# Attention heads written out, with private buffers for bias, raw weights and Q weights

### Which function is being tuned?

```python
q = layernorm(x) @ Wq                  # (2, 512, 1024) @ (1024, 4096)
k = ctx @ Wk;  v = ctx @ Wv
score = einsum("bqhd,bkhd->bhqk", q, k) * dh ** -0.5 + position_bias
score = where(mask, score, -inf)
probs = where(mask, softmax(score), 0)
x = x + tanh(g_xattn) * (einsum("bhqk,bkhd->bqhd", probs, v) @ Wo)
# then: x + tanh(g_ffn) * ffn(layernorm(x)): router, top 8 of 256 slots, softmax,
# mix of values, uncertainty gate
```

### Which lines change?

- Bias rows have eight slots instead of four, and each slot is refilled for the next head once its score tile is done.
- V's raw weights get a buffer of their own, and K's and Q's raw weights no longer share with others; K and Q weights of head g+3 are requested at the end of head g, and V's of head g+2 in head g.
- Q's split weights alternate between two buffers. The splits of K and Q for head g+2 stand behind the output copies of head g; before, those for g+1 stood between the score tiles of head g.
- The last third of a head's K/Q copies (kq part 2) moves from the end of a head to the beginning of the next, behind score tile 0 on VectorE.
- All 32 heads are written out on all engines.
- The operands of the sweep's first four steps are requested in head 30, ahead of its output stores; before, in head 31. There is a small reordering of ScalarE's steps in the second sweep.

```diff
-    bias_n = at("bias_n", part(VV, 4, 3), [P, 4, KW])
-    probs_n = at("probs_n", BIAS, [P, QT, TK])
+    bias_n = at("bias_n", (VV[0] + 3 * KB, 6 * KB), [P, T, KW])
+    probs_n = at("probs_n", part(BIAS, 1, 6), [P, QT, TK])
+    raw_n = {"k": raw[:, 0, :], "q": raw[:, 1, :], "v": at("raw_v", part(HIDE, 0, 4), [P, D])[:, :]}
+    wq_n = [w["q"], at("wq_odd", WO, [P, 2, D], F32R)]
...
+        def run_tight(head):
+
+            for g in range(H):
+                head(g, g == 0, g == H - 1)
+
+        def split_into(m, h):
+            return wq_n[h % 2] if m == "q" else w[m]
...
-                    sp.dma_start(bias_n[:, t % 4, :], bias_t[bass.ds(g * QT + (b * H * QT + qt), 1), :, bass.ds(window_key[b], KW)]
-                                 .rearrange("a p k -> p (a k)")).then_inc(bias_in[t % 4], DMA)
-
-                def next_bias(g, t):
-
-                    when(score_sb, T * g + t - 3)
-                    load_bias(g if t < T else g + 1, t % T)
+                    sp.dma_start(bias_n[:, t, :], bias_t[b * H * QT + g * QT + qt, :, bass.ds(window_key[b], KW)]).then_inc(bias_in[t], DMA)
+
+                def load_weight_n(m, h):
+
+                    if 0 < h < H:
+                        when(weight_lo[m], h)
+                    if h < H:
+                        sp.dma_start(raw_n[m].rearrange("p (c n) -> p c n", n=DH), w_dram[m][:, :, h * DH:(h + 1) * DH]).then_inc(weight_in[m], DMA)
 
                 def store_oT(g, b):
                     when(oT_lo, 2 * g + b + 1)
-                    sp.dma_start(oT_dram[bass.ds(g * (2 * B) + 2 * b, 2), :, :].rearrange("f p x -> p f x"),
+                    sp.dma_start(oT_dram[g * (2 * B) + 2 * b:g * (2 * B) + 2 * b + 2, :, :].rearrange("f p x -> p f x"),
                                  oT_n[:, b, :, :, :].bitcast(F32).rearrange("p f l x -> p f (l x)")).then_inc(oT_out, DMA)
 
-                def head(g, last):
-                    if not last:
-                        when(weight_lo["v"], g + 1)
-                        load_weight("k", g + 1)
-                        when(weight_lo["q"], g + 1)
-                        load_weight("q", g + 1)
+                def head(g, first, last):
+                    if last:
+                        load_ffn()
                     else:
-                        load_ffn()
+                        for t in range(T):
+                            when(score_sb, T * g + t + 1)
+                            load_bias(g + 1, t)
+                    if first:
+                        load_weight_n("k", 2)
+                        load_weight_n("q", 2)
+                    load_weight_n("v", g + 2)
+                    if g == H - 2:
+                        when(oT_out, 2 * DMA * g)
                         for k in range(4):
                             load_wo(k)
-                        when(oT_out, 2 * DMA * (H - 1))
-                        for k in range(4):
                             load_oT(k)
-                    next_bias(g, 4)
-                    next_bias(g, 5)
-                    if not last:
-                        when(weight_lo["k"], g + 2)
-                        load_weight("v", g + 1)
-                    next_bias(g, 6)
-                    next_bias(g, 7)
-                    if not last:
-                        for t in range(T, T + 4):
-                            next_bias(g, t)
                     for b in range(B):
                         store_oT(g, b)
+                    load_weight_n("k", g + 3)
+                    load_weight_n("q", g + 3)
...
-                load_weight("q", 0)
-                when(weight_lo["k"], 1)
-                load_weight("v", 0)
+                load_weight_n("q", 0)
+                load_weight_n("v", 0)
                 for b in range(B):
                     sp.dma_start(mask_n[:, b * QT:(b + 1) * QT, :], mask_t[b][:, :, bass.ds(window_key[b], KW)]).then_inc(mask_load, DMA)
-                for t in range(4):
+                load_weight_n("k", 1)
+                when(start_lo, 14)
+                for t in range(T):
                     load_bias(0, t)
-                head(0, False)
-                with sp.Fori(0, TURNS) as turn:
-                    for u in range(HEADS_PER_TURN):
-                        head(turn * HEADS_PER_TURN + (1 + u), False)
-                head(H - 1, True)
+                load_weight_n("q", 1)
+                load_weight_n("v", 1)
+                run_tight(head)
...
+                when(weight_lo["k"], H)
+                when(weight_lo["q"], H)
...
+                def weight_n(m, h):
+                    if h < H:
+                        dve.wait_ge(weight_hi[m], h + 1)
+                        into = split_into(m, h)
+                        less(into[:, LO, :], raw_n[m], into[:, HI, :]).then_inc(weight_lo[m], 1)
+
                 def head(g, first, last):
                     for t in range(T):
                         score(g, t)
-                        if not last and t == 1:
-                            weight("k", g + 1)
-                        if not last and t == 3:
-                            weight("q", g + 1)
+                        if t == 0:
+                            kq(g, 2)
+                        if first and t == 1:
+                            weight_n("k", 1)
                         if last and t in (2, 4, 6):
                             split_wo(t // 2 - 1)
                         if t == 5:
                             share_p(g, 0)
                     share_p(g, 1)
+                    if first:
+                        weight_n("q", 1)
 
                     def fill(n):
                         if last:
                     v_all(g)
                     for n in range(TT):
                         pT_tile(g, n)
-                    if not last:
-                        weight("v", g + 1)
+                    weight_n("v", g + 1)
                     fill(1)
                     if not last:
                         kq(g + 1, 1)
                     out_n(g, 0)
                     out_n(g, 1)
+                    weight_n("k", g + 2)
+                    weight_n("q", g + 2)
...
+                def weight_n(m, h):
+                    if h < H:
+                        act.wait_ge(weight_in[m], DMA * (h + 1))
+                        if m == "v" and h:
+                            act.wait_ge(v_ps, h)
+                        if m == "k" and h:
+                            act.wait_ge(kq_ps, 3 * h - 2)
+                        if m == "q" and h > 1:
+                            act.wait_ge(kq_ps, 3 * h - 3)
+                        copy(split_into(m, h)[:, HI, :], raw_n[m]).then_inc(weight_hi[m], 1)
+
                 def head(g, first, last):
-                    if not last:
-                        weight("k", g + 1, (kq_ps, 3 * g + 1))
+                    kq(g, 2)
                     for t in range(T):
                         exp(g, t)
-                        if t == 2 and not last:
-                            weight("q", g + 1, (kq_ps, 3 * g + 3))
+                        if first and t == 0:
+                            weight_n("k", 1)
                         if last and t in (1, 3, 5):
                             split_wo(t // 2)
                     vT_all(g)
+                    if first:
+                        weight_n("q", 1)
 
                     def fill(n):
                         if last:
                     v_all(g)
                     for n in range(TT):
                         pT_tile(g, n)
-                    if not last:
-                        weight("v", g + 1, (v_ps, g + 1))
+                    weight_n("v", g + 1)
                     fill(1)
                     if not last:
                         kq(g + 1, 1)
                     out_n(g, 0)
                     out_n(g, 1)
+                    weight_n("k", g + 2)
+                    weight_n("q", g + 2)
```

More of the change, by code:

```diff
@@ L324, in program @@
         weight_lo = {m: sem("weight_lo_" + m) for m in "qkvo"}
-        bias_in = [sem(f"bias_in{i}") for i in range(4)]
+        bias_in = [sem(f"bias_in{i}") for i in range(T)]
         bias_masked = sem("bias_masked")
@@ L521, in program @@
         marks = {mode: {} for mode in (TIGHT, PAIRED, GENERAL)}
-        n_mark = {n: i + 1 for i, n in enumerate(("std0", "rk", "router", "slots", "values", "query0", "std1", "query1",
+        n_mark = {n: i + 1 for i, n in enumerate(("rk", "router", "slots", "std0", "values", "query0", "std1", "query1",
                                                   "std2", "query2", "logvar", "sig", "gate"))}
@@ L762, in load_ffn @@
                 when(kq_ps, 3 * H)
+                when(weight_lo["k"], H)
+                when(weight_lo["q"], H)
                 sp.dma_start(wu_in[:, :, :], ffn_Wu1.rearrange("(p t) d -> p t d", p=P)).then_inc(f_load["wu"], DMA)
                 sp.dma_start(wq_in[:, :], ffn_Wq).then_inc(f_load["wq"], DMA)
-                when(weight_lo["v"], H)
```

(45 more changed lines are left out.)

### What does the profiler show before the change?

How to read it: one execution, slowest core, us unless ns; L and a number is a source line. 1 busy time by engine, 2 the same in 40 slices (tenths; PEclk the granted TensorE clock), 3 DMA queues, 4 the chain that set the end, 5 groups by cost and what they waited for, 6 DMA issues and landing times.

```text
span 1498.3 us, 21482 instructions
## 1 busy us (share of the span) xinstructions
PE 1337.8 (89%) x6831; PEld 1130.1 (75%) x6831; DVE 702.3 (47%) x1450; ACT 551.0 (37%) x1146; POOL 192.5 (13%) x280
## 2 busy tenths in 40 slices
PE   3799998989898989898989898948999989999977
PEld 2687787778777877787778777837888867788865
DVE  7654454445444544454455445514222266455445
ACT  3343443344334433443344334414111133353422
POOL 0121121112111211121112111200000005002020
PEclk9999999999999999999999999977999999999986
DMA  7233443443344334433443344373555557466622
GB/s 240 58 98 115 135 118 92 118 136 110 92 118 139 107 92 118 138 108 92 126 136 102 92 132 131 102 230 137 191 193 196 189 170 282 159 223 235 226 76 114
DMA packets 194753, 212.21 MB, mean 142 GB/s; under 512 B 13554, under 2 KB 145652, under 8 KB 194548
## 3 DMA queue, kind: packets, MB, share of 16 engines
q1 hardware_dynamic: 194676, 211.35, 45.5%
HBM read 173.56 MB, written 37.75 MB: 141 GB/s over the span
## 4 chain that ended last, share of the span: by engine, by line
PE 67%; DMA 10%; issue 7%; DVE 7%; ACT 6%; SPq 2%; DVEq 1%; ACTq 0%
PE proj_ps L1781 23%; DMA raw<-in_L_xattn_Wk_dram 9%; PE turn_ps L2262 9%; PE score_ps L2262 8%; PE head_ps L2180 3%; PE turn_ps L1781 3%; PE score_ps L1772 3%; PE proj_ps L2262 3%; PE turn_ps L1767 2%; PE out_ps L2180 2%; PE score_ps L1767 2%; ACT wk L2566 2%; ACT wq L2566 2%; PE out_ps L2262 1%; PE head_ps L2262 1%
## 5 line engine op out<-in xcount | busy, mean ns | idle before, releaser
L1781 PE MATMUL proj_ps<-xnT_p,wq 128*128 128x512 f32 x1536 | 362.7, 392 | 1.4 <-DVE xnT_p L987 1.4
L1781 PEld LDWEIGHTS proj_ps<-xnT_p,wq 128*128 128x128 f32 x1536 | 286.0, 188 | 60.8 <-DVE xnT_p L987 1.8
L904 POOL TENSOR_TENSOR bias_n<-bias_n,hide_n 128x192 f32<-128x192 f32 x256 | 148.9, 596 | 864.3 <-DMA bias_n<-in_fside_Bx32xSxS_dram 812.4
L987 DVE TENSOR_TENSOR wo_n<-wo_in,wo_n 128x1024 fp32r<-128x1024 f32 x96 | 126.4, 1318 | 244.1 <-ACT wo_n L2566 243.9
L1772 PE MATMUL score_ps<-kT_n,qT_p 128*128 128x192 f32 x768 | 136.8, 289 | 100.9 <-DVE row L1352 100.9
L1772 PEld LDWEIGHTS score_ps<-kT_n,qT_p 128*128 128x128 f32 x768 | 123.5, 199 | 129.8 <-DVE row L1352 127.3
L2566 ACT ACTIVATE wo_n<-wo_in 128x1024 fp32r<-128x1024 f32 x96 | 101.7, 1059 | 278.3 <-PE out_ps L2262 140.5
L1781 PE MATMUL turn_ps<-ctxT_n,wv 128*128 128x384 f32 x768 | 189.6, 357 | 0.0
L2842 ACT ACTIVATE probs_n<-probs_n,row 128x192 f32<-128x192 f32 x256 | 114.8, 449 | 130.6 <-DVE row L1352 130.4
L988 DVE SCALAR_TENSOR_TENSOR qT_p<-proj_ps,qT_p 128x512 fp32r<-128x512 f32 x64 | 44.3, 692 | 250.6 <-ACT qT_p L2566 250.6
L2262 PE MATMUL turn_ps<-wo_n,oT_in 128*128 128x512 f32 x576 | 150.3, 396 | 0.0
(11 more groups left out here) (227 smaller groups left out, 1451.7 us busy)
## 6 DMA issues: line engine op xcount, KB each, us to landing
wo_in<-in_L_xattn_Wo_dram SPq DMA_DIRECT2D x96, 512.0 KB, 4.3
oT_dram<-oT_n SPq DMA_DIRECT2D x64, 512.0 KB, 3.2
bias_n<-in_fside_Bx32xSxS_dram SPq DMA_DIRECT2D x256, 96.0 KB, 2.2
raw<-in_L_xattn_Wk_dram SPq DMA_DIRECT2D x32, 512.0 KB, 5.4
raw<-in_L_xattn_Wq_dram SPq DMA_DIRECT2D x32, 512.0 KB, 6.6
raw<-in_L_xattn_Wv_dram SPq DMA_DIRECT2D x32, 512.0 KB, 4.2
oT_in<-oT_dram SPq DMA_DIRECT2D x32, 512.0 KB, 4.0
oT_in<-oT_dram SPq DMA_DIRECT2D x64, 256.0 KB, 2.7
```

What stands on the lines that cost most here:

```text
L904: nc.gpsimd.tensor_tensor(bias_n[:, n % 4, :], bias_n[:, n % 4, :], hide_n[:, n, :], ALU.add).then_inc(bias_masked, 1)
L987: return V.tensor_tensor(dst, src, hi.bitcast(F32), ALU.subtract)
L1781: return pe.matmul(dst[:, 0:cols.stop - cols.start], w[m][:, a, c * DH:(c + 1) * DH], src[:, b, c, cols], start=(n == 0), stop=(n == 3 * N ...
```

### How long did it take before?

| what | value |
|---|---|
| median of 3 runs | 1502.6 us |
| the profiled execution, its own time | 1500.49 us |
| its span | 1498.3 us |
| TensorE products busy | 1337.8 us (89%) |
| VectorE busy | 702.3 us (47%) |
| ScalarE busy | 551.0 us (37%) |
| GpSimd busy | 192.5 us (13%) |
| mean granted TensorE clock | 0.961 of full |
| DMA mean rate | 142 GB/s |

### What was predicted before the run?

TensorE's own work, plus waits between its products, was taken to bound the head stage. 1502.6 - 94 - 1.4 - 26 = 1381, plus 1 us for leftover waits, gave 1382 us, range 1368 to 1400.

### What happened to the run time?

Change in run time: -9.4%.

The changed kernel took 1361.8 us (median of four runs, 1361.1 to 1366.6) against 1504.3 us for the kernel before in its four runs: a ratio of 0.9061, 95% interval 0.9031 to 0.9090.

A forecast was written before the change was run, and what follows sets the result against it.

The forecast's parts named there:

- this place and this cause: Head stage: TensorE waits 78.7 us in 55 waits for VectorE's softmax step, queued with K and Q splits behind freshly landed weights.
- The 30 middle heads: Heads 1 to 30: 892.5 us, 29.75 each, become 798 us at 26.6 each, a gain of 94 us.
- the gapless head of 26.6: Head 0: its 28.06 us without its one wait of 1.44 is 26.6 us of gapless work at full clock.
- The turns of the loop: Middle heads: turns of the five-head loop stall VectorE up to 4.2 us; writing heads out removes them, within the 94 us.
- VectorE's six unexplained stalls: Head stage: VectorE stalls six times, up to 4.2 us, for nothing the profile shows; taken as six loop turns.
- The fear that written-out code is fetched too slowly: All heads: each pays a 4.2 us stall and as much in clock, 35 us a head, near 1620 us; slower 0.02.
- Bias slots: Head stage: eight slots, with bias rows arriving a head ahead, listed among the changes that remove the waits.
- The last head: Last head: 49.8 us becomes 24 with operands fetched in head 30 and bias already there, a gain of 26 us.
- The sweeps: Sweeps: already straight code at 313.7 busy us in 320, so they stay as they are.
- Head 0 and the ends: Head 0 loses its one wait, a gain of 1.4 us; no term for start or end.
- the forecast's 121 us: Whole kernel: gains of 94, 1.4 and 26 us, less 1 us added for leftover waits.

### Why was the prediction right in its mechanism and too small in its sum?

**Main cause.** The K and Q weight splits had stood in the queues of VectorE and ScalarE among the softmax steps of the score tiles, waiting for weights requested only just before; each score step behind them came late, and TensorE, which bounds the head stage, waited. Moving the splits behind the output copies and the loads a head ahead is worth 107 of the 142.5 us: with the splits alone back among the score tiles the kernel took 1426.3 us, with their loads late as well 1469.0, against 1361.8. The forecast named this place and this cause. Both of these kernels kept the second buffer for Q's split weights and the moved K/Q copies, whose own share was not measured. The Trainium skill (page "TensorE: Matmul & The Clock Gate", section "Architectural detail: the array is 16× 32×32, not 1× 128×128") calls the queues of ScalarE and VectorE strictly first in, first out; the trace agrees: with raw weights there in time, a score step whose inputs were ready still stood behind a 1.22 us split and its 0.67 us wait.

**The 30 middle heads: forecast -94 us, measured -110.2 (892.5 to 782.3).** This term was mis-sized, and it is the largest miss. The forecast took head 0 of the kernel before, 28.06 us, less the one wait of 1.44 us that the profile printed, as the gapless head of 26.6. A gapless head is 26.08 us. The score stage of that head 0, with the next product behind it:

```profile
65.54 0.47 PE L1772 MATMUL score_ps<-kT_n,qT_p 128*128 128x192 f32 x3
...
66.52 0.58 PE L1772 MATMUL score_ps<-kT_n,qT_p 128*128 128x192 f32 x3
...
67.49 0.47 PE L1772 MATMUL score_ps<-kT_n,qT_p 128*128 128x192 f32 x3
...
69.24 0.47 PE L1772 MATMUL score_ps<-kT_n,qT_p 128*128 128x192 f32 x3
...
72.66 0.47 PE L1772 MATMUL score_ps<-kT_n,qT_p 128*128 128x192 f32 x3
...
73.51 4.35 PE L1781 MATMUL proj_ps<-ctxT_n,wk 128*128 128x384 f32 x24
```

The stage lasted from 64.67 to 73.51 us, 8.84, where the undisturbed pace of 0.86 a tile gives 6.86; so its late tiles had cost 1.98, and 28.06 less 1.98 is 26.08. From 69.24 to 72.66 two steps took 3.42 us in place of 1.72, a loss of 1.70 where 1.44 is printed. The other 0.28 has no printed wait at all; most of it lies between 65.54 and 67.49, where two steps took 1.95. Together that is some 0.5 us a head, 16 us over thirty. The Trainium skill (page "Perfetto Trace Analysis", section "Tensor Engine Instruction (MATMUL, LD_WEIGHTS)") says that the profiler estimates the end of such an instruction, so idle time printed from such an end is itself an estimate. The 1.44 against 1.70 fits that, but the product behind the wait also took longer (0.58 us for 0.47), and the two weren't separated.

**The turns of the loop: forecast as one of the causes, right in that they cost, wrong as a saving of its own.** Five heads behind a turn took 32.1 to 33.5 us against 29.1. The forecast took VectorE's six unexplained stalls for six turns; five of them, 4.1 to 4.2 us each, are turns, and the sixth is 0.3 us inside a head. With nothing but the heads written out, the kernel before fell by only 11.8 us, from 1503.0 to 1491.2, with two of its five runs near 1480. The 4.2 us stall of VectorE was gone, but TensorE's two waits of 1.0 to 1.2 us a head were left, and in some heads one grew to 1.5 to 3.0 us; in five of these TensorE then ran at its lower clock level and the head took 31 to 33 us. Only without those waits does the straight code run at 26.08 us in every head. The fear that written-out code is fetched too slowly did not come true: 782.25 busy us in 782.25. (Its time was also added up wrongly: 30 heads at 35 us in place of 26.6 are 252 us on top of 1381, some 1633 and not 1620.)

**Bias slots.** The forecast gave them no term of their own. With four slots again the changed kernel took 1375.4 us: 13.6 us.

**The last head: forecast 49.8 to 24 us, measured 28.7.** The cause was right: with only the sweep's first operands requested in head 31 again the kernel took 1375.6 us, and TensorE stood 14.8 us behind ScalarE's wait for Wo. The forecast's 24 us left out that the first three Wo splits still stand among this head's score tiles; TensorE waits 0.6, 1.1 and 1.9 us behind them and then turns its first 128x128 blocks at the lower clock level, 1.97 us for eight against 1.04; the granted clock of this head is 0.82.

**The sweeps: forecast "stay as they are", measured -9.6 us in the trace.** This step failed outright. The change also moves ScalarE's copy of the router product ahead of a square root that has to wait for the variances. In the old order TensorE stood 4.5 us for that copy and ran slower behind it; with that order alone put back the kernel took 1369.5 us, 7.7 more, and its sweeps 403.6 us against 396.0. The remaining 2.0 us go with another wait of TensorE, 1.7 us, which the kernel before has and the changed one hasn't; its cause isn't shown. The reordering was named among the changes and got no term, because the windows showed the sweeps nearly full, 313.7 us of 320. The 6.3 us that were missing there are these two waits (4.5 and 1.7) and one of 0.15.

**Head 0 and the ends: forecast -1.4 us, measured +1.7 in head 0, +2.5 before it, +3.1 in the end.** Head 0 of the changed kernel still splits K for head 1 among its tiles and waits 1.87 us, then falls to the lower clock level for some tiles (0.79 us for 0.47). With only the heads written out in the kernel before, head 0 took 28.04 us, so writing out is not what made it longer. The end has the same products and took 60.7 us in this one profiled execution at a granted clock of 0.63; in the traces of four kernels with a part of the change put back (the splits, the splits with late loads, the bias slots, the sweep operands) it took 57.5 to 57.8 us at 0.68, as before, so the 3.1 us are no cost of the change. The start took 66.7 to 67.2 us at a clock of 0.90 in all seven traces with written-out heads, and 64.7 at 0.95 in the one trace with the loop; whether writing out costs these 2 us or that one trace is fast by chance isn't shown.

**The sum.** Against the forecast's 121 us the two larger misses, 16 us of head floor and 8 to 10 us of sweep, both went the fast way, and 5 us of the last head and 3 of head 0 the other. In the profiled spans start and end took another 5.6 us, but the medians differ by 8.9 us more than the spans, as the profiled execution after was a slow one and that of before a fast one. The parts aren't additive: undone one by one they give 107.2, 13.6, 13.7 and 7.7 us, and the written-out code 11.8 in the old kernel, 154 in all against 142.5. What the loop would cost in the changed kernel wasn't tried.

### What carries over to other kernels?

- Work for the next stage that shares an in-order engine with a short, urgent step belongs where that engine is idle anyway; here two splits of 1.2 us in the wrong place cost 2.2 us a head though their data was there, and some 3.6 us (107.2 us over 30 heads) with it late.
- To find the gapless time of a repeated stage, take the step from start to start of undisturbed tiles (0.86 us here) times their number; don't subtract the idle time printed for TensorE.
- Read every hunk of a diff against the waits of its own stage, small reorderings in a stage that looks full among them: one here was worth 7.7 us.

### What did the runs show of the hardware that was not expected?

- Waits only a little longer were often followed by the lower clock level. With the splits back among the score tiles TensorE waited some 0.6 and 1.0 us a head, and the granted clock of heads 1 to 30 was 1.00. With their weights late as well it waited mostly 1.2 and 1.0 us, and twelve times 1.6 to 3.7; the granted clock was 0.97, and eleven heads of thirty took 29.4 to 32.9 us in place of 28.8. Nine of the twelve longer waits, the shortest 1.67 us, were followed by score products of 0.79 us in place of 0.47; three, of 1.59, 1.81 and 2.93 us, were not. So the length of one wait does not decide it here. The Trainium skill (page "TensorE: Matmul & The Clock Gate", section "HAM oscillation — how this bites in real kernels") tells of waits for loads between groups of products after which the next group starts at the lower clock; this trace agrees in kind, with 0.79 against 0.47 us, though TensorE waited here for VectorE's softmax step and not for a load itself.
- TensorE ran the written-out code of the 30 middle heads without a stop (782.25 us busy of 782.25), while each turn of the loop in the kernel before held VectorE for 4.1 to 4.2 us.
